# Score and maximum matmuls of attention as four 32-column matmuls each

**Trace summary.** The page is one execution under the profiler, slowest core; times in us unless marked ns, Lnnn a source line. Parts: engine busy times, 40 slices in busy tenths (PEclk is TensorE's granted clock), DMA queues, the critical chain, the costliest instruction groups (busy, mean ns, idle before and its releaser), DMA issues.

```text
span 755.2 us, 12245 instructions
## 1 busy us (share of the span) xinstructions
PE 674.7 (89%) x4290; PEld 371.1 (49%) x4290; DVE 544.7 (72%) x1432; ACT 455.3 (60%) x962; POOL 149.5 (20%) x229
## 2 busy tenths in 40 slices
PE   5687789899999999999999999989995189999994
PEld 4555444343333453333333323344534089999994
DVE  6662678888888986888898899962634457677762
ACT  1532437367777766776778777766781356666651
POOL 2000223032211233114322302110106201211122
PEclk9867779799999999999999999999997579999997
DMA  7526034633007033006800015000105454555100
GB/s 252 123 75 143 14 71 92 159 85 85 1 1 168 1 85 84 2 1 157 291 1 2 1 37 187 1 28 1 56 2 196 136 171 135 199 196 192 50 24 18
DMA packets 42112, 66.54 MB, mean 88 GB/s; under 512 B 3822, under 2 KB 31985, under 8 KB 41466
## 3 DMA queue, kind: packets, MB, share of 16 engines
q1 hardware_dynamic: 39746, 59.44, 28.5%
q0 software_dynamic: 2304, 6.31, 2.3%
HBM read 39.36 MB, written 26.78 MB: 88 GB/s over the span
## 4 chain that ended last, share of the span: by engine, by line
PE 78%; DVE 8%; ACT 6%; issue 3%; DMA 2%; POOL 2%; SPq 1%; POOLq 0%; DVEq 0%; ACTq 0%
PE bank L1323 17%; PE bank L1373 15%; PE bank L1401 15%; PE bank L1507 9%; PE bank L1490 8%; PE bank L1266 4%; ACT probs L873 2%; PE bank L1426 2%; PE bank L1295 1%; PE bank L1473 1%; DVE chunk_max L1124 1%; PE bank L1450 1%; DVE masked L1130 1%; PE bank L1246 1%; PE bank L1304 1%
## 5 line engine op out<-in xcount | busy, mean ns | idle before, releaser
L873 ACT ACTIVATE probs<-bank 128x512 f32<-128x512 f32 (+3 forms) x640 | 294.4, 540 | 91.3 <-PE bank L1401 89.6
L1124 DVE TENSOR_REDUCE chunk_max<-bank 128x1 f32<-128x512 f32 x384 | 251.1, 685 | 33.7 <-PE bank L1373 32.1
L1373 PE MATMUL bank<-stacks 96*128 96x512 bf16 (+3 forms) x640 | 197.9, 363 | 4.0 <-DVE chunk_max L1130 2.1
L1401 PE MATMUL bank<-stacks 104*128 104x512 bf16 (+3 forms) x640 | 187.7, 355 | 5.8 <-DVE stacks L1156 2.0
L1323 PE MATMUL bank<-probs,v_sb 128*17 128x512 f32 (+3 forms) x1280 | 149.0, 538 | 1.9 <-POOL probs L768 1.8
L1130 DVE CUSTOM_DVE_ANT_0 masked<-bank,causal 128x128 bf16<-128x128 f32 (+3 forms) x256 | 120.6, 484 | 19.9 <-PE bank L1373 19.0
L1373 PEld LDWEIGHTS bank<-stacks 96*128 96x128 bf16 x640 | 55.3, 99 | 146.6 <-DVE chunk_max L1124 78.9
L768 POOL TENSOR_SCALAR_AFFINE_SELECT probs<-probs 128x512 f32<-128x512 f32 x64 | 40.6, 636 | 313.1 <-ACT probs L873 312.9
L1401 PEld LDWEIGHTS bank<-stacks 104*128 104x128 bf16 x640 | 62.3, 100 | 73.3 <-ACT probs L873 22.3
L1507 PE MATMUL bank<-w_split,acts 128*128 128x256 f32 x576 | 79.2, 282 | 0.0
L1507 PEld LDWEIGHTS bank<-w_split,acts 128*128 128x128 f32 x576 | 73.8, 189 | 1.5 <-issue 0.8
(11 more groups left out here) (143 smaller groups left out, 539.7 us busy)
## 6 DMA issues: line engine op xcount, KB each, us to landing
stacks<-qk_rows SPq DMA_DIRECT2D x6, 1536.0 KB, 12.2
w_raw<-w_in SPq DMA_DIRECT2D x8, 1024.0 KB, 5.0
w_raw<-w_down SPq DMA_DIRECT2D x8, 1024.0 KB, 8.0
qk_rows<-part SPq DMA_DIRECT2D x32, 192.0 KB, 2.8
slot_rows<-empty SPq DMA_DIRECT2D x1, 5140.0 KB, 29.6
slots_sb<-slot_rows SPq DMA_DIRECT2D x8, 514.0 KB, 4.1
qk_rows<-part SPq DMA_DIRECT2D x32, 128.0 KB, 2.4
stacks<-qk_rows SPq DMA_DIRECT2D x8, 384.0 KB, 4.5
```

The source lines that it names most:

```text
L873: act.activation(probs[:, s % 3, h, 0:width], of_ring(*ev)[:, 0:width], ACT.Exp)\
L1124: dve.tensor_reduce(to, src[:, 0:QB], AX.X, ALU.max).then_inc(max_read, 1)
L1373: pe.matmul(bank[MAX_BANKS[u % 3]][:, 0:width], stack(g, 0)[0:KR, h, q0:q0 + P], stack(g, 1)[0:KR, h, c * QB:c * QB + width], start=True, ...
L1401: pe.matmul(of_ring(*ev)[:, 0:QB - lo], stack(g, 1)[0:KR + MR, h, kt * P:(kt + 1) * P], stack(g, 0)[0:KR + MR, h, b * QB + lo:(b + 1) * QB ...
```

**Timings so far.**

| what | us |
|---|---|
| median of three runs (lowest, highest) | 751.23 (748.62, 753.21) |
| the profiled execution, its own time | 756.97 |
| span of its profile | 755.2 |
| TensorE busy (share of the span) | 674.7 (89%) |
| VectorE busy | 544.7 (72%) |
| ScalarE busy | 455.3 (60%) |
| maximum matmuls (L1373), busy, 640 of them | 197.9 |
| score matmuls (L1401), busy, 640 of them | 187.7 |
| value matmuls (L1323), busy, 1280 of them | 149.0 |

**Computes.**

```python
h = _layernorm(x, axis=-1) * (1 + ca) + sa
qkv = jnp.einsum('bsd,ed->bse', h, w_qkv) + b_qkv
...
scores = jnp.einsum('bhqd,bhkd->bhqk', q, k) / math.sqrt(Hd)
scores = scores + causal[None, None]
attn = jax.nn.softmax(scores, axis=-1)
out = jnp.einsum('bhqk,bhkd->bhqd', attn, v)
...
x = x + ga * attention_output
h = _layernorm(x, axis=-1) * (1 + cb) + sb
x = x + gb * _L0_ffn_ref(h, gate_weight, wi, wo)   # top-1 of 8 experts, capacity 320
```

**Change tried.** Each maximum that is issued while block 4 or a later one is being scored, and each score of blocks 4 to 14, becomes four matmuls of 32 stationary columns that write 32 partitions each of the same bank with the same moving operand. Earlier ones and the scores of block 15 stay single matmuls of 128 columns. The semaphore is raised by the last of the four. The plan is the same.

```diff
+COLUMNS_FROM = NB
...
+            scoring = 0
             for ev in plan:
...
+                if ev[0] == "scores":
+                    scoring = ev[1]
                 if ev[0] == "max":
...
-                    pe.matmul(bank[MAX_BANKS[u % 3]][:, 0:width], stack(g, 0)[0:KR, h, q0:q0 + P],
-                              stack(g, 1)[0:KR, h, c * QB:c * QB + width], start=True, stop=True).then_inc(max_scored, 1)
+                    step = CT if COLUMNS_FROM <= scoring else P
+                    for j in range(0, P, step):
+                        mm = pe.matmul(bank[MAX_BANKS[u % 3]][j:j + step, 0:width],
+                                       stack(g, 0)[0:KR, h, q0 + j:q0 + j + step],
+                                       stack(g, 1)[0:KR, h, c * QB:c * QB + width], start=True, stop=True)
+                    mm.then_inc(max_scored, 1)
...
-                    pe.matmul(of_ring(*ev)[:, 0:QB - lo], stack(g, 1)[0:KR + MR, h, kt * P:(kt + 1) * P],
-                              stack(g, 0)[0:KR + MR, h, b * QB + lo:(b + 1) * QB], start=True, stop=True)\
-                        .then_inc(ring_filled, 1)
+                    step = CT if COLUMNS_FROM <= n < NG * NB - 1 else P
+                    for j in range(0, P, step):
+                        mm = pe.matmul(of_ring(*ev)[j:j + step, 0:QB - lo],
+                                       stack(g, 1)[0:KR + MR, h, kt * P + j:kt * P + j + step],
+                                       stack(g, 0)[0:KR + MR, h, b * QB + lo:(b + 1) * QB], start=True, stop=True)
+                    mm.then_inc(ring_filled, 1)
```

**Effect.** Run time went down by 1.2%.

The changed kernel takes 742.11 us (median of four, 738.50 to 747.84) against 750.95 us (four, 748.62 to 753.21): a ratio of 0.9877, 95% interval 0.983 to 0.9923, so 5.8 to 12.8 us less. The profiled execution took 743.89 us, its span is 742.2 us. TensorE's matmuls went from 4290 to 6747, as did its weight loads.

What follows compares the result with a forecast made beforehand. The prediction took the order of TensorE's work to bound the kernel from 200 to 400 us. Removing 21 us at value steps and giving 8 us back left net 13 us less: 738 us, range 724 to 753.

Steps and rivals of the forecast that it cites:

- TensorE sets the pace where the change acts: From 200 to 400 us: TensorE busy 97.7 and 98.3 us of each 100, VectorE 13 to 15% behind.
- Four 32-column matmuls run side by side in the time of one of 128: Split maxima and scores: each streams in about the 0.22 us that one full-width matmul takes.
- The rival that more instructions cost issue or load time: Some 45 more instructions per value step, 15 ns per split matmul over about 900: 760 us; slower by over 1%, chance 0.13.
- The change of form costs 0.20 us at each of 104 value steps, 21 us: Value steps, blocks 4 to 14: 0.09 us too much going in, 0.11 coming out; removing both saves 21 us.
- Projections, row turns (transposes of row maxima) and head turns stay full width, and some 40 such places among split matmuls give 8 us back: Full-width work now between split matmuls: some 40 places at 0.2 us each lose 8 us.
- VectorE leaves room, so all of the net 13 us comes through: VectorE's load would rise from 87 to about 92%, leaving room for the net 13 us on TensorE's own path.

**Why the kernel gained 9 us, and what the prediction had right and wrong.**

**The cause of the outcome.** Each place where TensorE goes from full-width matmuls (128 columns) to 32-column ones, or back, costs about 0.1 us. The value matmuls have 17 columns at 32-column places, so nearly every value step stood between two such places. With maxima and scores in 32-column form, 215 of them vanish in blocks 4 to 14 at 107 ns each (22.9 us), and 80 new ones appear at 93 ns each (7.4 us). That it is the change of form, and not narrowness, was shown by three runs: with only the maxima split the kernel took 780.8 us, 29.5 more than before; with 64 columns in place of 32 it took 761.6 us; with only the neighbours of each value step split it took 748.1 us, and the 0.1 us stood one matmul further away.

The Trainium skill, page "TensorEngine Tiling (Array Packing)", section Tiling Modes (Key Properties), says that changing the tiling mode, not just the tile, drains TensorE. The traces agree and give the price, 0.08 us into the values and 0.125 us out of them. They also show that the new form's weights are not loaded ahead: at a change the first load starts at most 5 ns before its matmul, elsewhere 0.21 us before it (median). Whether the 0.1 us is the emptying or the load behind it was not separated.

Point by point:

- *TensorE sets the pace where the change acts.* Right: it was busy 98 us of each 100, and what left its steps left the kernel's time.
- *Four 32-column matmuls run side by side in the time of one of 128.* Right: from score to score it is 188 ns after and 190 before (165 steps), and with the projections split into four as well, the steps inside a projection took 109 ns, no longer than before. The rival that more instructions cost issue or load time, with 760 us, fell. Its sum was also off: 15 ns for each of 900 split matmuls and the 8 us make 772 us, and only if 12 of the 21 us were removed all the same is it 760. 819 were split.
- *The change of form costs 0.20 us at each of 104 value steps, 21 us.* Right: from a score into the values 290 became 209 ns, out of them to a maximum 874 became 749, and at the value steps it was 20.3 us in all.
- *Projections, row turns (transposes of row maxima) and head turns stay full width, and some 40 such places among split matmuls give 8 us back.* Right in size, partly by luck. Row turns have 8 columns and behave as narrow: their 10 places did not cost but gained 2.7 us. The 80 new single changes stand at projections (28), head turns (transposes of a finished block, 22), and token turns and output projections (the start of the work behind attention, 30, which the prediction did not name): at 93 ns, 7.4 us. A further 1.7 us lies inside those places: 21 steps between two matmuls of one projection, output projection or token turn grew, most by 50 to 100 ns.
- *VectorE leaves room, so all of the net 13 us comes through.* This is the step that failed in part. VectorE's load rose to 93.2 of 100 from 300 to 400 us (92 was forecast; over blocks 4 to 14 it went from 84 to 87), but no term stood for the waits that come with it. Of the steps without a change of form, 20 that lead to a maximum grew by 2.7 us in all, 14 that lead to a score by 1.9 us. In 32 of these 34 the next matmul starts 52 to 67 ns after VectorE or ScalarE has ended a read in the same kind of bank; of the 637 other steps to a maximum or score, 48 follow such a read by 50 to 70 ns. TensorE waited for a bank there. 13 other steps shrank by 1.8 us. So, net of those, about 3 us were lost to bank waits, and 1.7 inside the full-width places.

The timeline of TensorE in the kernel after shows one such wait:

```profile
302.64 0.48 PE L1411 MATMUL bank<-stacks 104*32 104x512 bf16 x4
303.01 0.24 PE L1379 MATMUL bank<-stacks 96*32 96x128 bf16 x4
303.08 0.39 PE L1411 MATMUL bank<-stacks 104*32 104x512 bf16 x4
303.30 0.39 PE L1379 MATMUL bank<-stacks 96*32 96x512 bf16 x4
```

From the first score to the next maximum it is 0.37 us, between two pieces of the same form; the next score to its maximum takes 0.22. The maximum at 303.01 starts 57 ns after VectorE's last read of a maximum ended.

The forecast of 738 us, 13 less, came out as 742.1, 9 less. At equal clock the traces give 11 less: the 2.8 us lost to waits and the 2.7 us gained at the row turns, neither of them in the sum, nearly cancel, so the total came closer than its terms. The rest lies within the spread of the runs.

**What to carry to other kernels.**

Where small matmuls at 32-column places alternate with full-width ones, count the changes of form, not the matmuls: here each cost 0.1 us, half of a 512-column bf16 matmul, and splitting the full-width ones into four cost nothing. The form must be the same all along the run of work: splitting only the maxima, or into 64 columns beside 32, made the kernel slower, and splitting only the neighbours of the value steps gained 3 us of the 9. When the pacing engine gets shorter steps, add a term for the waits on the engines that read its banks, even if these are idle 7 to 13% of the time: here they took back about 3 us.

**What the runs showed of the hardware that was not expected.**

TensorE's granted clock in the opening stretch, which the change doesn't touch, differs between executions. Windows of the kernel before, and of the one with only the neighbours of value steps split (the clock is the third number from the end):

```profile
35.00:50.00 15.00, 13.66 (x44) 8.56 (x45) 9.58 (x42) 2.38 (x3) 0.00 (x0) 0.50 0.36 87
```

```profile
35.00:50.00 15.00, 13.25 (x46) 8.71 (x47) 9.49 (x42) 2.38 (x3) 0.00 (x0) 0.61 0.36 87
```

With 0.61 in place of 0.50 there, and other differences of the clock up to 200 us, block 4 began 5.4 us earlier in the second. The code up to there is the same in all kernels of this study, and two of the six traces started block 4 some 5 us earlier than the other four. So a difference of a few us between two single executions of this kernel says nothing; the paired steps of the stretch that was changed do.

A transpose of 8 columns counts as the narrow form: the step from the row turns to a score fell from 321 to 101 ns when the scores were split into 32 columns, and stayed at 317 with 64.
